# Context products one double step later, gate's tanh and one relu moved, the e columns of G by one instruction

## What was changed

The context product of double step i moves on TensorE from step 2i+3 to step 2i+5 (the last to step 14), and the evictions of the context (cT_hi on ScalarE, cT_lo on VectorE) from steps 6, 10, 14 to 8, 12 and behind the last step. The gate's tanh leaves the steps: it becomes two instructions over two tiles each, in slots 1 and 2 of the next body. The relu of hr goes from ScalarE, steps 0 and 1, to GpSimd, step 4. The two copies that fill the e columns of G become one maximum of a value with itself, and e_leak becomes a fourth row of e_out.

```diff
-CONTEXT = (6, 10, 14)
+PV_STEPS = (5, 7, 9, 11, 13, 14)
+CONTEXT = (8, 12, STEPS)
+HR_STEP = 4
+GATE_SLOTS = (1, 2)
...
-            if p0 is not None and s % 2 == 1 and 0 <= s - 3 < UNITS:
-                context((s - 3) // 2)
+            if p0 is not None and s in PV_STEPS:
+                context(PV_STEPS.index(s))
...
-                nc.vector.tensor_copy(G[:, t % 2, 0, :, OD:E1], e_out[:, t, 2, :].unsqueeze(2))
-                nc.vector.tensor_copy(G[:, t % 2, 1, :, OD:E1], e_leak[:, t, :].unsqueeze(2)).then_inc(g1_done.sem, 1)
+                nc.vector.tensor_tensor(G[:, t % 2, :, :, OD], e_out[:, t, 2:4, :], e_out[:, t, 2:4, :],
+                                        ALU.max).then_inc(g1_done.sem, 1)
...
         for slot in range(SLOTS + 1):
+            if p2 is not None and slot in GATE_SLOTS:
+                t = 2 * GATE_SLOTS.index(slot)
+                act.wait_ge(gl_done.sem, gl_done.upto(p2, t + 2))
+                nc.scalar.activation(gl[:, t:t + 2, :], gl[:, t:t + 2, :], ACT.Tanh, scale=0.5).then_inc(gate_done.sem, 1)
...
-            for t in at(GATE_STEPS, s - 1) if p1 is not None else ():
-                act.wait_ge(gl_done.sem, gl_done.upto(p1, t + 1))
-                nc.scalar.activation(gl[:, t, :], gl[:, t, :], ACT.Tanh, scale=0.5).then_inc(gate_done.sem, 1)
...
+                if p1 is not None:
+                    act.wait_ge(hr_done.sem, hr_done.upto(p1, T))
                 for t in range(T):
                     nc.scalar.activation(hn[:, t, :], x_sb[:, t, :], ACT.Identity, ...)
-            if p1 is not None and s < 2:
-                if s == 0:
-                    act.wait_ge(ln2_done.sem, ln2_done.upto(p1, T))
-                for t in (2 * s, 2 * s + 1):
-                    nc.scalar.activation(hr[:, t, :], hn[:, t, :], ACT.Relu).then_inc(hr_done.sem, 1)
+        if p0 is not None:
+            context_high(KC - 1)
...
         for s in range(STEPS):
+            if p1 is not None and s == HR_STEP:
+                pool.wait_ge(ln2_done.sem, ln2_done.upto(p1, T))
+                settle(pool)
+                for t in range(T):
+                    nc.gpsimd.tensor_scalar(hr[:, t, :], hn[:, t, :], 0.0, None, ALU.max).then_inc(hr_done.sem, 1)
```

More of the change, by code:

```diff
@@ L56 @@
 MIDDLE = 1
-HY_STEP = 12
+HR_STEP, HY_STEP = (4, 12)
 HEADS2 = UNITS // 2
-CONTEXT = (6, 10, 14)
+PV_STEPS = (5, 7, 9, 11, 13, 14)
+CONTEXT = (8, 12, STEPS)
 NORM = 13
@@ L62 @@
 NEXT_SLOT, ADJ_SLOT = (7, 8)
-EXP_SLOTS, ELU_SLOTS, MIX_SLOT = ((4, 8), (4, 9), 6)
+GATE_SLOTS, EXP_SLOTS, ELU_SLOTS, MIX_SLOT = ((1, 2), (4, 8), (4, 9), 6)
 LEAVE = tuple(min(FIRST + 2 + n, STEPS) if n < EARLY else FIRST + 1 + n for n in (2, 5, 8, 11))
@@ L207, in graph_layers @@
     u_sb, m_sb = sb("u_sb", [P, T, AH]), sb("m_sb", [P, T, AH])
-    e_in, e_out = sb("e_in", [P, T, 3, AH]), sb("e_out", [P, T, 3, AH])
-    e_leak = sb("e_leak", [P, T, AH])
+    e_in, e_out = sb("e_in", [P, T, 3, AH]), sb("e_out", [P, T, 4, AH])
     a_neg = sb("a_neg", [P, T, AH])
@@ L251, in graph_layers @@
     hi2_done, lo2_done = sig("hi2_done", KC), sig("lo2_done", KC)
-    th_done, h1_done, gl_done, gate_done = sig("th_done", T), sig("h1_done", T), sig("gl_done", T), sig("gate_done", T)
+    th_done, h1_done, gl_done, gate_done = sig("th_done", T), sig("h1_done", T), sig("gl_done", T), sig("gate_done", 2)
     tw_done, sd_done, dm_done, diag_done = sig("tw_done", T), sig("sd_done", T), sig("dm_done", 1), sig("diag_done", 1)
@@ L649, in mix @@
                 dve.wait_ge(w1_done.sem, w1_done.upto(p2, t + 1))
-                dve.wait_ge(gate_done.sem, gate_done.upto(p2, t + 1))
+                dve.wait_ge(gate_done.sem, gate_done.upto(p2, t // 2 + 1))
                 v = h1[:, t, :, :].rearrange("p h e -> p (h e)")
@@ L795, in vector_body @@
                 divide(q, p1, chain_d1)
+        if p0 is not None:
+            context_low(KC - 1)
         if p1 is not None and (EARLY - 1) % 3 == 0:
@@ L922, in scalar_body @@
                 nc.scalar.activation(e_out[:, :, 2, :], e_in[:, :, 2, :], ACT.Exp, bias=shift_c[:, :]).then_inc(e_done.sem, 1)
-                nc.scalar.activation(e_leak[:, :, :], e_in[:, :, 2, :], ACT.Exp, scale=LEAK, bias=shift_c[:, :]).then_inc(e_done.sem, 1)
+                nc.scalar.activation(e_out[:, :, 3, :], e_in[:, :, 2, :], ACT.Exp, scale=LEAK, bias=shift_c[:, :]).then_inc(e_done.sem, 1)
             if p1 is not None and s - MIDDLE in FACTORS:
@@ L1027, in gpsimd_body @@
                 nc.gpsimd.tensor_tensor(G[:, t % 2, 1, :, 0:OD], h1[:, t, :, :],
-                                        e_leak[:, t, :].unsqueeze(2).broadcast_to([P, AH, OD]), ALU.mult).then_inc(g2_done.sem, 1)
+                                        e_out[:, t, 3, :].unsqueeze(2).broadcast_to([P, AH, OD]), ALU.mult).then_inc(g2_done.sem, 1)
             if p1 is not None and s - MIDDLE in FACTORS:
```

## The computation

```python
h = jnp.maximum(_layernorm(x), 0.0)
q, k, v = _heads(h @ Wq + bq), _heads(h @ Wk + bk), _heads(h @ Wv + bv)
probs = softmax(einsum('bhqd,bhkd->bhqk', q, k) / sqrt(64) + where(adj, 0, NEG))
x = x + einsum('bhqk,bhkd->bhqd', probs, v).merge_heads() @ Wf + bf

f = jnp.maximum(_layernorm(x), 0.0)
h = einsum('bnd,ade->bane', f, W); th = tanh(h)
attn = th @ w_src + swapaxes(th @ w_dst, 2, 3)
attn = softmax(where(adj, where(attn >= 0, attn, 0.2 * attn), -999.0))
o = elu(merge_heads(attn @ h + b))
gate = sigmoid(f @ H_w.T + H_b)
x = x + gate * o + (1 - gate) * f
```

## Where the time went without the edit

| what | before |
|---|---|
| median of 3 runs | 1626.31 us (1622.8 to 1630.54) |
| the profiled execution's own time, its span | 1620.8 us, 1619.0 us |
| busy TensorE, VectorE, ScalarE, GpSimd | 1355.2, 1241.5, 910.2, 724.1 us |
| mean granted TensorE clock | 0.955 |
| one body, steps 0 to 4 (780 to 801 us): busy PE, DVE, ACT, POOL | 16.39, 13.84, 15.33, 9.06 of 21.00 us |
| steps 5 to 8 (801 to 816.4 us) | 12.85, 11.24, 12.61, 4.76 of 15.40 us |
| steps 9 to 14 (816.4 to 834 us) | 13.12, 15.56, 12.17, 10.47 of 17.60 us |
| output, transposes, projections (834 to 876 us) | 41.00, 35.27, 16.17, 19.61 of 42.00 us |
| tanh of the gate on ScalarE (L882) | 34.0 us, 64 of 531 ns |
| relu of hr on ScalarE (L952) | 30.8 us in all |

### Its profile

How to read it: one execution, slowest core, us unless ns; L and a number is a source line. 1 busy time by engine, 2 the same in 40 slices (tenths; PEclk the granted TensorE clock), 3 DMA queues, 4 the chain that set the end, 5 groups by cost and what they waited for, 6 DMA issues and landing times.

```text
span 1619.0 us, 35012 instructions
## 1 busy us (share of the span) xinstructions
PE 1355.2 (84%) x11920; PEld 1091.1 (67%) x11920; DVE 1241.5 (77%) x3048; ACT 910.2 (56%) x2183; POOL 724.1 (45%) x799
## 2 busy tenths in 40 slices
PE   5697988889798898979889897988979898897664
PEld 4385857767586776857677685766758576685554
DVE  4338878878887887878788787878778787777876
ACT  4557474665737466483746738365574736657230
POOL 4024444545444363545446344543634445353453
PEclk9899999999999999999999999999999999999876
DMA  5000000101000010100001010000101001000000
GB/s 156 1 27 1 27 20 2 47 1 45 0 23 23 0 45 0 38 7 23 23 0 45 0 32 13 15 31 0 45 0 32 13 0 45 0 23 0 10 11 20
DMA packets 37646, 34.28 MB, mean 21 GB/s; under 512 B 18401, under 2 KB 37601, under 8 KB 37601
## 3 DMA queue, kind: packets, MB, share of 16 engines
q1 hardware_dynamic: 37600, 33.71, 6.8%
HBM read 21.12 MB, written 12.58 MB: 21 GB/s over the span
## 4 chain that ended last, share of the span: by engine, by line
issue 33%; POOL 22%; PE 19%; ACT 13%; DVE 11%; DMA 1%; POOLq 1%; SPq 0%; ACTq 0%; DVEq 0%
ACT probs L897 6%; PE bank L452 4%; ACT probsT L918 4%; PE bank L421 4%; DVE Mp L604 3%; POOL part L965 3%; POOL xb L1000 3%; POOL hy L1020 3%; POOL h L994 2%; POOL h L971 2%; POOL G L1043 2%; POOL G L1042 2%; PE bank L348 2%; PE bank L413 2%; DVE nmax L730 2%
## 5 line engine op out<-in xcount | busy, mean ns | idle before, releaser
L604 DVE SCALAR_TENSOR_TENSOR Mp<-bank,d_neg,adj_n 128x256 bf16<-128x256 f32 x768 | 317.8, 478 | 54.2 <-PE bank L368 52.9
L897 ACT ACTIVATE probs<-bank,nmax 128x256 f32<-128x256 f32 x384 | 177.1, 475 | 126.6 <-DVE nmax L730 126.6
L1033 POOL TENSOR_TENSOR X<-G,X 128x792 bf16<-128x792 f32 x64 | 109.6, 1712 | 261.9 <-ACT X L927 261.8
L452 PE MATMUL bank<-probsT,v_sb 128*64 128x256 f32 x768 | 117.4, 431 | 113.6 <-ACT probsT L918 113.6
L399 PE MATMUL bank<-X,Mp 128*128 128x66 bf16 x4608 | 185.7, 200 | 2.0 <-DVE Mp L604 2.0
L399 PEld LDWEIGHTS bank<-X,Mp 128*128 128x128 bf16 x4608 | 177.5, 102 | 9.3 <-issue 3.9
L730 DVE TENSOR_REDUCE nmax<-bank 128x2 f32<-128x512 f32 x192 | 123.1, 682 | 69.5 <-PE bank L421 68.5
L452 PEld LDWEIGHTS bank<-probsT,v_sb 128*64 128x64 f32 x768 | 52.1, 148 | 151.1 <-ACT probsT L918 115.3
L965 POOL TENSOR_TENSOR part<-part 128x198 f32<-128x198 f32 x128 | 75.6, 614 | 157.5 <-DVE part L625 157.5
L368 PE MATMUL bank<-sT,sel 128*128 128x256 bf16 x384 | 77.2, 284 | 58.6 <-DVE Mp L604 56.9
L1027 POOL TENSOR_TENSOR G<-h,e_leak 128x384 f32<-128x384 f32 x64 | 58.2, 919 | 141.8 <-ACT e_leak L923 136.4
(11 more groups left out here) (149 smaller groups left out, 3938.6 us busy)
## 6 DMA issues: line engine op xcount, KB each, us to landing
x_sb<-in_x SPq DMA_DIRECT2D x16, 768.0 KB, 4.7
out<-hy SPq DMA_DIRECT2D x32, 384.0 KB, 2.4
adj_u<-in_adj SPq DMA_DIRECT2D x16, 128.0 KB, 4.4
adjT_u<-in_adjT SPq DMA_DIRECT2D x16, 128.0 KB, 2.4
y<-in_Wq SPq DMA_DIRECT2D x1, 576.0 KB, 6.0
hr<-in_Wk SPq DMA_DIRECT2D x1, 576.0 KB, 8.9
hy<-in_Wv SPq DMA_DIRECT2D x1, 576.0 KB, 9.1
gl<-in_Wf SPq DMA_DIRECT2D x1, 576.0 KB, 10.0
```

Of the source, the lines that this page charges most:

```text
L452: last = nc.tensor.matmul(ctx[side * HD:(side + 1) * HD, g * NODES:(g + 1) * NODES], v_sb[:, 2 * g + k, head * HD:(head + 1) * HD], probsT ...
L604: last = nc.vector.scalar_tensor_tensor(Mp[:, n % 2, k, j, :], o[:, k * NODES:(k + 1) * NODES], d_neg[:, t, head + k:head + k + 1], adj_n[ ...
L897: nc.scalar.activation(probs[:, n % 4, q, :], o[:, q * NODES:(q + 1) * NODES], ACT.Exp, bias=nmax[:, n % 4, q:q + 1], accum_out=rsum[:, n ...
L1033: nc.gpsimd.tensor_tensor(X[:, t, 2, :, :, :].rearrange(f3), G[:, t % 2, :, :, :].rearrange(f3), X[:, t, 1, :, :, :].rearrange(f3), ALU.su ...
```

## A guess before measuring

A loop over TensorE, VectorE and ScalarE was taken to bound the attention steps. The terms gave 4.9 us per pair, 78 us for 16 pairs, cut to 65 for ScalarE: 1560 us, 1525 to 1600 in 8 of 10 cases.

## Measured

Change in run time: -1.0%.

The kernel after takes 1607.29 us (median of 5 runs, 1605.75 to 1614.05), the kernel before 1624.9 us beside it. The ratio is 0.9895, with a 95% interval of 0.9872 to 0.9917: 17.6 us or 1.1% faster, where 65 us were forecast. The profiled execution's span is 1607.4 us, at a mean granted clock of 0.945 (before: 1619.0 us, 0.955).

What follows compares the result with a forecast made beforehand.

Steps and rivals of the forecast that it cites:

- The loop loses the context product alone: Attention double steps: product delayed by a double step runs before TensorE's eviction wait; about 1.1 us each, 4.4 us per pair.
- VectorE is nearly full and sets the pace: Later attention steps: VectorE, not the three-engine loop, was said to bound the time; no size given.
- tanh 0.8: The 0.51 us tanh before the exponentials moves to the projections, where TensorE is the limit: about 0.8 us per pair.
- columns 0.65: Copies of the e column: one maximum for two copies saves some 1.3 us per pair, half on the path.
- relu minus 1 us per pair: Relu on GpSimd fills idle time but may hold up VectorE: a loss of 1 us per pair.
- The way to the other side: Scores await the same eviction, no loop gain; GpSimd relus stall VectorE 1 us per pair: about 1640 us; slower 0.05.

## Looking back

### Why the prediction was wrong

The forecast was 1560 us, 65 us less; 17.6 us came. The direction was right, and so was the mechanism: a context product that TensorE does ahead of its wait for ScalarE's evictions, and not behind it, leaves the loop of scores, maxima, exponentials and evictions. The sum was wrong: the work of a product was counted where it leaves, not whether it cost anything there, and not where it goes. With the context products and their evictions moved and nothing else changed, the kernel took 1615.6 us against 1625.9: 10.3 us, where this term of the forecast came to 70 (4.4 us for each of 16 pairs).

**The main cause.** The change takes one product per pair out of a place where it was all but free, and puts one more behind the last scores, where it costs its full length. With the first product, and its wait, left out of the kernel before, nothing was won: 1629.8 us against 1624.1. A part of that is TensorE's clock, which fell too (0.952 to 0.936); but also with idle matmuls in the gaps of both kernels, which keep the granted clock at 1.00 in the middle bodies, the stretch that the first product left is no shorter, 7.76 us before and 7.93 after. With the last product left out of the kernel after, the time fell from 1607.3 to 1588.8 us, by 18.5 us or 1.16 us per pair. Behind the last scores two products became three.

**"The loop loses the context product alone, about 1.1 us, in the four or so double steps that this loop bounds: 4.4 us per pair."** This is the step that failed. Where no other run is named, the lengths that follow are from the two kernels with idle matmuls in the gaps, means of twelve bodies.
- In the first of the four, the loop did not end at ScalarE's evictions. TensorE has to transpose dmax, the maximum that the graph attention needs, before the next scores, and dmax waits for eight products of 1.0 us on GpSimd and the sums of them on VectorE. In the kernel before, the product hid that wait and outlasted it by 0.2 us. After, TensorE waits for dmax, 56.4 us in all without the idle matmuls, and dmax comes 0.2 us later: 7.7 us behind the second scores in every kernel with the relus on GpSimd, 7.5 in every one without. So the double step became 0.2 us longer. With the transpose moved behind the scores the kernel took 1599.4 us, 7.9 us less. Not more, since TensorE then waited longer for the evictions at the scores (54.4 us in all instead of 26.5), and VectorE takes the maxima of those scores behind the same work.
- In the other three the product did leave. From the end of the evictions to the next scores it is 1.60, 1.61 and 1.91 us before and 0.96, 0.67 and 0.67 after, 2.8 us less. But the stretches shrink from 6.40, 7.43 and 6.71 us to 5.84, 6.39 and 6.12, by 2.2 us per pair, since other engines take some of it back. The maxima of the fourth scores begin 0.97 us behind them and not 0.38, because VectorE is still at the graph attention's factor G and at the gate (in one body without idle matmuls: scores until 798.97, maxima at 800.22). The exponentials of the fifth wait 0.69 us for ScalarE and not 0.03, because the eviction of the context moved there with the product (in the same body at 806.48, exponentials at 807.05). Those of the fourth gain about as much (0.74 to 0.03), since that eviction and the gate's tanh no longer stand ahead of them. So the 2.2 us hold a share of the tanh, and no run takes the two apart at a steady clock.
- The tail behind the last scores was not in the sum at all. In the bodies without a slow clock it grew from 17.1 to 18.1 us.

The sum should have been 2.2, less 1.0 for the tail and 0.2 for the first double step: 1.0 us per pair, 16 us for 16 pairs. The bodies of the two filled kernels that meet no slow clock differ by as much (94.2 and 93.2 us). That this is also close to the 17.6 us measured is in part chance: the middle bodies of the kernels without filling differ by 0.45 us only, as more of the slow clock falls on them after the change, while the first body, which has no dmax, is 3.7 us shorter.

**"VectorE is nearly full and sets the pace" in the later steps.** VectorE does set it for a part of them: in a body of the kernel after TensorE waits 1.98 us at 820.51 for its comparisons. But that is one gap. The products do not fall into it, and what stands in TensorE's list behind it is on the path.

**The small terms: tanh 0.8, columns 0.65, relu minus 1 us per pair, 7 us in all.** The sum was about right: without the moved products the rest of the change gave 4.3 us (ratio 0.997, 0.9956 to 0.9984). Its three parts were not run one by one. For the tanh there is a row: in that run the exponentials of the fourth scores wait 0.33 us for ScalarE instead of 0.74. The saving on the columns did not come. The maximum did not escape GpSimd: 727 ns in the mean, against 705 and 171 for the two copies, and still 1.69 us while GpSimd makes X. Only the second, short copy was saved, 0.15 us of VectorE's time four times per pair. The GPSIMD Engine Reference of the Trainium skill says in its section "Specifications" that GpSimd's way to SBUF is shared with VectorE, and contended by VectorE instructions with two SBUF inputs as well as by those in a 2-port mode. That rule spoke against the forecast saving, since the maximum has two inputs; the trace agrees, with 1.69 us beside GpSimd and 0.2 us without it. The relus on GpSimd take 1169 ns each, 529 on ScalarE, but they fill idle time of GpSimd (ahead of the products that make G it idled 9.5 us in one body before, 5.1 after); two of VectorE's normalisations beside them grew from 0.61 to 0.86 us together, on the way to dmax.

**The way to the other side** that the prediction named, no gain since the next scores wait for the same eviction, was half right: up to 26.5 us of that wait remain at the scores. But three double steps did gain.

**The clock is not the cause.** It looked like one: the mean granted clock fell from 0.955 to 0.945. Idle matmuls in the gaps won 17.1 us in the kernel after. But they won 18.7 us in the kernel before as well, and the ratio of the filled kernels (1590.2 to 1608.8, 0.988) is that of the unfilled ones (0.9895). In the middle bodies alone the clock takes 0.3 us more from the kernel after (the filling wins 1.49 us there, 1.19 before), some 5 of the 47 us that are missing.

### What to carry to other kernels

Before an instruction is moved out of a wait, look in the trace for the next thing that the same engine waits for behind it: if that becomes ready only about when the instruction ends, as dmax here, the instruction was free and its move frees nothing. Then follow it to its new place. A software pipeline that is one step deeper has one step more to drain in each body, and here that drain lay on the path of TensorE and cost 1.0 of 2.2 us. Take one instance out of each of the two places, and look at the granted clock of these runs too: together they told more than all sums.

### What was not expected of the hardware

Idle matmuls made both kernels faster, by 18.7 us (1608.8 against 1627.5) and by 17.1 us (1590.2 against 1607.3). The granted clock of TensorE shows two levels. In the kernel after it falls from 1.0 to 0.5 behind the wait for dmax, in which TensorE did nothing for 3.6 us. These are windows of that body, 1 us each (us, TensorE busy, clock):

```profile
789.00:790.00 1.00, 0.00 (x0) 1.00 0.00 0
790.00:791.00 1.00, 0.60 (x2) 0.57 0.00 0
791.00:792.00 1.00, 1.00 (x3) 0.50 0.00 0
...
794.00:795.00 1.00, 1.00 (x11) 1.00 0.00 0
```

In this body the fall comes when the work is back, so that it hits the scores (2.08 us instead of 1.13), which the other engines wait for. The page "TensorE: Matmul & The Clock Gate" of the Trainium skill, Part 1, gives 1.2 GHz for the idle and 2.4 GHz for the busy state, which agrees with the two levels of these rows, 0.50 and 1.00.

So in these two kernels, with mean clocks of 0.955 and 0.945, 1.1% could be won back. And the same list of work meets the slow clock at different places from body to body: of the stretches behind the last scores of the kernel after, seven of twelve took 18.1 or 18.2 us and five 19.7 or 19.8. A single body is a poor witness; the means of many, or kernels with the gaps filled, are better ones.
